# One chunk of an FFN's sums given to GpSimd, three buffers for the hidden planes, and a reordered last third, in a one-block vision transformer

## The chip, the core and the metric

One NeuronCore of a Trainium2 chip runs the whole program. The metric is the device time in microseconds (us) of one execution. The engines are named as in the profile: PE (TensorE), DVE (VectorE), ACT (ScalarE), POOL (GpSimd), SP (which issues most DMAs). Each works through its own queue in program order; semaphores tie the queues together.

## The reference

32 images of 96 x 96 are cut into 36 patches each; with two class tokens this makes T = 38 tokens of width 256, 1216 in all. Everything is fp32.

```
h = concat(cls_tok, class_token, patches @ W.T + b) + pos        # 1216 x 256
n = layernorm(h)
q, k, v = (n @ w_lat) @ w_heads for each of q, k, v              # latent width 64, 16 heads of 16
h = h + softmax(causal(q k^T / 4)) v @ w_proj + b_proj
s = layernorm(h) @ Win + bin_                                    # width M = 64
g = sum over 16 inner units of relu(s * W1 + b1) * W2, + b2      # per token and per column of M
out = h + g @ Wout + bout
```

## The kernel before

The tokens lie in 10 tiles of up to 128 (`TS`, `TN`: tile 8 has 116, tile 9 has 76). Attention works on 16 units u of two images each (76 tokens); two units are one group q. The order on every engine is written out by hand: a function `half(u)` is called for u = 0 to 15 on each of PE, DVE, ACT and POOL, and code ahead of and behind that loop fills and drains the pipeline. Units are interleaved with the patch products and the first layernorm of later tiles and with the projection, second layernorm and FFN of earlier ones.

One unit goes like this. PE: `scores(u)`. DVE: `softmax(u)` (maximum and subtraction). ACT: `exponentials(u)`. PE: `p_transposes(u)`. ACT: `keep_PT(u)`. PE: `attend(u)`. DVE: `weighted_values(u)`. PE: `y_transposes(u)`. ACT: `keep_yT(u)`. Once per group, PE computes `latents(q)`, `queries_keys(q)` and `values(q)`, ACT copies with `keep_lat` and `keep_qk`, and DVE spreads the values with `spread_v` (`Vbd`). `half(u)` on DVE does softmax(u+1) and weighted_values(u); on PE y_transposes(u-1), p_transposes(u), scores(u+1), attend(u). scores(u+1) waits until yT of unit u-1 is copied.

One tile t then goes through `project(t)` (PE), `residual2(t)` with statistics (DVE), `rstd_2(t)` (POOL), `normalize2(t)` (DVE), `xn2_transposes(t)` (PE), `keep_xn2T(t)` (ACT). POOL adds the output bias with `add_bout(t)`.

The FFN works in seven chunks (`CHUNKS`) of one or two tiles: 0 is tile 0, 1 is tiles 1 and 2, 2 is tiles 3 and 4, 3 is tiles 5 and 6, and 4, 5, 6 are tiles 7, 8, 9. The 64 columns, twice (inner units 0 to 7 and 8 to 15), fill 128 partitions, so a chunk has `KH` = 8 planes `hid[:, b, k, :]`. `ffn_in(i)` (PE) and `keep_s(i)` (ACT) make s. For chunks 0 to 3 ACT makes all eight planes in two runs (`hidden(i, low)` and `high`), with one signal of `hid_made` after each run. DVE multiplies by W2 and adds up in `weigh(i, 0)` and `weigh(i, 1)`: two tensor_scalar, six scalar_tensor_tensor, and one addition of the last two planes into g. For chunks 4 to 6 ACT makes planes 0 to 3, DVE 4 and 5, POOL 6 and 7 (`hidden` on each), and `hidden_sum` on PE multiplies by diagonal matrices and sums in PSUM, from where ACT copies with `keep_g`. `ffn_out(t, i)` (PE), `result(t)` (DVE) and a DMA from SP end each tile.

There are two buffers (i % 2) of s and hid. PSUM has 8 banks; banks 0 to 3 serve scores, PT, y and yT; 4 to 7 the rest. `latents(q)` writes bank 6, from which `spread_v(q-1)` reads values, hence the wait of PE for `V_kept`. POOL's queue in halves 12 to 15 holds only rstd_2 and add_bout of tiles 6, 7, 8.

Of the kernel before, what the change touches and what calls it, by code (L numbers as in the profile page):

```python
# [71 lines left out]
def build(nc, xT, wT, table, small_in, att_w_in, ffn_w_in, out):  # L72
    with ExitStack() as ctx:
# [46 lines left out]
        xn, xn2 = sb("xn", [128, NT, D]), sb("xn2", [128, NT, D])  # L120
# [16 lines left out]
        s = sb("s", [128, 2, 256])  # L137
        hid = sb("hid", [128, 2, KH, 256])
# [14 lines left out]
        lqk_ps, lv_ps = bank[:, 6, 0:GT], bank[:, 6, GT:GT + UT]  # L153
# [996 lines left out]
```

## Time and profile before

| | |
|---|---|
| median of 3 runs | 149.23 us (149.22 to 149.93) |
| profiled execution | 149.27 us, span 147.3 us |
| busy share of the span | PE 89%, PE weight loads 67%, DVE 68%, ACT 49%, POOL 31% |
| chain that ended last | PE 62%, DVE 19%, DMA 5%, ACT 4%, issue 4%, POOL 2% |
| DMA | inputs land in the first 25 us; after that the outputs alone |

In the table of stretches each engine has its busy time and, in brackets, its number of instructions; PEld is the weight load of PE, which overlaps its matmuls, and PEclk is the granted clock as a share of 2.4 GHz. In a timeline a line is: start in us, duration in us, engine, line of the kernel, operation, output<-input with shapes, count, and in square brackets the idle time of the engine just before and what ended it. Lines with a count above one merge neighbours, and their durations run from the first start to the last end. A matmul in fp32 shows twice in the count. The last output DMA takes the time between the end of the last DVE operation and the end of the span.

### The profile page before, as it was taken

How to read it: one execution, taken by the hardware profiler on the slowest of the kernel's cores; microseconds unless marked ns; L12 is line 12 of the kernel's file. 1: busy time of each engine (PE TensorE's matmuls, PEld its weight loads, DVE VectorE, ACT ScalarE, POOL GpSimd, SP SyncE). 2: the span in 40 equal slices, each digit the busy share in tenths (PEclk: the TensorE clock that was granted, in tenths of full speed). 3: DMA queues.
4: the chain of work that ended last, by engine and by line, in shares of the span. 5: the costliest groups of instructions: out<-in, count | busy, mean ns of one | idle time of the engine just before them, and what ended most of it. 6: DMA issues, size and time to landing. Idle time of an engine off the chain costs nothing.

```text
span 147.3 us, 3396 instructions
## 1 busy us (share of the span) xinstructions
PE 131.5 (89%) x1330; PEld 98.6 (67%) x1330; DVE 100.2 (68%) x240; ACT 71.6 (49%) x170; POOL 45.8 (31%) x86
## 2 busy tenths in 40 slices
PE   6889999799999999999999999979979896865971
PEld 2468876466876877787677777758756674555960
DVE  3044749657857738696984958397998997688711
ACT  1201141462464287657336434788849855571910
POOL 0127689500623052142204403040404012342910
PEclk9999999999999999999999999999999998799999
DMA  4999996000000000000000010000000102000301
GB/s 128 399 404 403 398 396 238 0 0 4 2 0 4 0 2 4 2 0 4 0 0 4 0 40 0 0 2 4 0 0 4 36 4 102 5 0 0 109 21 33
DMA packets 5255, 10.15 MB, mean 69 GB/s; under 512 B 568, under 2 KB 2168, under 8 KB 5240
## 3 DMA queue, kind: packets, MB, share of 16 engines
q1 hardware_dynamic: 4520, 8.59, 15.5%
q10 hardware_dynamic: 720, 1.35, 2.6%
q8 instruction: 10, 0.16, 0.5%
q14 instruction: 5, 0.04, 0.1%
HBM read 8.69 MB, written 1.25 MB: 67 GB/s over the span
## 4 chain that ended last, share of the span: by engine, by line
PE 62%; DVE 19%; DMA 5%; ACT 4%; issue 4%; POOL 2%; SPq 1%; DVEq 0%; POOLq 0%
PE bank L732 16%; PE bank L820 6%; PE bank L793 6%; PE bank L836 6%; DMA x_sb<-in_xT 5%; DVE hid L598 4%; PE bank L774 4%; PE bank L758 3%; PE bank L747 3%; PE bank L804 3%; PE bank L829 3%; PE bank L787 3%; DVE smax L547 3%; PE bank L863 3%; DVE P L552 2%
## 5 line engine op out<-in xcount | busy, mean ns | idle before, releaser
L732 PE MATMUL bank<-w_tok,x_sb 128*128 128x256 f32 (+2 forms) x120 | 30.2, 390 | 1.1 <-DMA x_sb<-in_xT 0.8
L237 POOL TENSOR_SCALAR ve<-mv 128x1 f32<-128x1 f32 (+2 forms) x20 | 4.5, 224 | 78.7 <-DVE mv L575 41.1
L732 PEld LDWEIGHTS bank<-w_tok,x_sb 128*128 128x128 f32 (+2 forms) x120 | 20.7, 184 | 6.3 <-DMA x_sb<-in_xT 2.0
L388 ACT ACTIVATE P<-P 76x608 f32<-76x608 f32 x16 | 11.4, 710 | 20.8 <-DVE P L552 20.8
L420 ACT ACTIVATE hid<-s,small 128x256 f32<-128x256 f32 (+3 forms) x44 | 20.4, 536 | 1.6 <-DVE g L603 1.5
L547 DVE TENSOR_REDUCE smax<-bank 76x16 f32<-76x608 f32 x16 | 12.4, 778 | 11.0 <-PE bank L793 11.0
L820 PEld LDWEIGHTS bank<-Vbd,PT 114*64 114x64 f32 (+3 forms) x384 | 12.9, 130 | 4.1 <-issue 4.0
L820 PE MATMUL bank<-Vbd,PT 114*64 114x51 f32 (+3 forms) x384 | 14.7, 222 | 0.0
L552 DVE TENSOR_TENSOR P<-bank,smax 76x304 f32<-76x304 f32 x32 | 13.6, 465 | 0.6
L539 DVE TENSOR_TENSOR Vbd<-bank,small 114x512 f32<-114x512 f32 x16 | 10.3, 685 | 3.8 <-PE bank L774 3.8
L531 DVE SCALAR_TENSOR_TENSOR xn<-tok,mv,rstd 128x256 f32<-128x256 f32 (+2 forms) x10 | 8.8, 884 | 5.5 <-POOL rstd L239 5.5
L365 ACT ACTIVATE xnT<-bank 128x256 f32<-128x256 f32 (+2 forms) x10 | 3.8, 375 | 18.1 <-PE bank L740 18.1
L793 PEld LDWEIGHTS bank<-Kz,Qm 64*76 64x76 f32 x256 | 10.0, 144 | 3.7 <-issue 3.7
L836 PE MATMUL bank<-ffn_w,yT 128*128 128x256 f32 (+2 forms) x40 | 12.1, 427 | 0.4 <-ACT yT L398 0.3
L793 PE MATMUL bank<-Kz,Qm 64*76 64x76 f32 x256 | 12.3, 235 | 0.0
L239 POOL TENSOR_TENSOR rstd<-ve,minus_half 128x1 f32<-128x1 f32 (+2 forms) x20 | 11.5, 577 | 1.7
L232 POOL TENSOR_TENSOR tok<-tok 128x256 f32<-128x256 f32 x10 | 8.4, 846 | 8.9 <-DMA tok<-in_table 8.8
L598 DVE SCALAR_TENSOR_TENSOR hid<-hid,small 128x256 f32<-128x256 f32 (+1 forms) x24 | 10.1, 483 | 0.0
L571 DVE TENSOR_TENSOR tok<-bank,tok 128x256 f32<-128x256 f32 (+2 forms) x10 | 4.2, 422 | 7.3 <-PE bank L836 7.3
L394 ACT ACTIVATE PT<-bank 114x456 f32<-114x456 f32 x16 | 8.8, 549 | 0.7 <-PE bank L804 0.2
L804 PE MATMUL bank<-small,P 76*114 76x76 f32 (+1 forms) x96 | 9.1, 230 | 0.0
L774 PE MATMUL bank<-att_w,lat_v 64*114 64x256 f32 x64 | 8.9, 397 | 0.0
(71 smaller groups left out, 227.5 us busy)
## 6 DMA issues: line engine op xcount, KB each, us to landing
x_sb<-in_xT SPq DMA_DIRECT2D x9, 384.0 KB, 11.3
tok<-in_table SPq DMA_DIRECT2D x9, 256.0 KB, 11.1
out<-tok SPq DMA_DIRECT2D x8, 128.0 KB
ffn_w<-in_ffn_w SPq DMA_DIRECT2D x1, 768.0 KB, 10.8
w_tok<-in_wT ACTq DMA_DIRECT2D x2, 256.0 KB, 4.2
att_w<-in_att_w ACTq DMA_DIRECT2D x1, 448.0 KB, 7.3
x_sb<-in_xT SPq DMA_DIRECT2D x2, 192.0 KB, 4.4
tok<-in_table ACTq DMA_DIRECT2D x1, 256.0 KB, 5.2
```

The source lines that it names most:

```text
L239: pool.tensor_tensor(r[0:n, t:t + 1], ve[0:n, t:t + 1], minus_half[0:n, :], ALU.pow).then_inc(done, 1)
L388: act.activation(P[:, u % 2], P[:, u % 2], ACT.Exp, scale=SCALE).then_inc(exp_done, 1)
L420: last = act.activation(hid[:, i % 2, k, 0:n], s[:, i % 2, 0:n], ACT.Relu, bias=fb1[:, k:k + 1], scale=fw1[:, k:k + 1])
L547: dve.tensor_reduce(smax[:, u % 2], scores_in(u), AX_X, ALU.max).then_inc(max_done, 1)
L552: dve.tensor_tensor(P[:, u % 2, :, 4 * h:4 * h + 4, :], scores_in(u)[:, h].rearrange("p (b n) k -> p b n k", b=UI), smax[:, u % 2, h, :].r ...
L598: dve.scalar_tensor_tensor(hid[:, b, k, 0:n], hid[:, b, k, 0:n], fw2[:, k:k + 1], hid[:, b, k - 2, 0:n], ALU.mult, ALU.add).then_inc(weigh ...
L732: last = mm(tile_in(dst, t), x_sb[:, t, k, 0:n], w_tok[:, k, :], start=(k == 0), stop=(k == KC - 1))
L774: last = mm(bank[0:S3 * T, 6 + i, b * D:(b + 1) * D], lat_v[rows, q, b, :, :].rearrange("p g t -> p (g t)"), wvh[rows, :], start=True, sto ...
L793: last = mm(dst[:, h, 4 * b + 2 * c:4 * b + 2 * c + 2, :].rearrange("p a k -> p (a k)"), Qm[rows, q % 2, c, i, :, :].rearrange("p a t -> p ...
L804: last = pe.transpose(PT_in(u)[0:n * T, at:at + 2 * T], P[:, u % 2, b, s0:s0 + n, :].rearrange("p s k -> p (s k)"), ident[0:UT, 0:UT])
L820: last = mm(y_in(u)[64 * b:64 * b + wide, hh:hh + n, :].rearrange("p h d -> p (h d)"), PT[0:n * T, u % 2, at:at + wide], Vbd[0:n * T, q % ...
L836: last = mm(tile_in(dst, t), yT[:, c, TS[t]:TS[t] + TN[t]], wproj[:, c, :], start=(c == 0), stop=(c == DC - 1))
```

## The change

It has six parts.

1. latents(1) goes to bank 5, and its wait for `V_kept` moves behind it, to queries_keys(1).
2. Three buffers of s and hid (i % 3); waits for free buffers follow. xn2 shares the storage of xn.
3. Every plane that ACT makes has its own signal, and `weigh` and `hidden_sum` wait for each plane. hidden_sum takes the planes in the order 0, 1, 4, 5, 2, 3, 6, 7.
4. Chunk 2 leaves DVE: POOL multiplies two blocks of four planes by W2 (128x1024 elements each, `weigh`), adds them (`fold`, 128x1024), then 128x512 and 128x256 (`fold_on`), with `g2_made` as signal.
5. weigh(1, 1) on DVE moves from half 11 to the end of half 12, behind residual2(6).
6. Behind the loop, hidden(5) goes ahead of weigh(3, 1), hidden_sum(5) ahead of the ffn_outs of chunk 3, result and ffn_out of tile 4 move behind the loop, result(1) and ffn_out(1) move down, and the last tiles use other banks.

```diff
-        xn, xn2 = sb("xn", [128, NT, D]), sb("xn2", [128, NT, D])
+        xn = sb("xn", [128, NT, D])
-        s = sb("s", [128, 2, 256])
-        hid = sb("hid", [128, 2, KH, 256])
+        s = sb("s", [128, 3, 256])
+        hid = sb("hid", [128, 3, KH, 256])
...
-        lqk_ps, lv_ps = bank[:, 6, 0:GT], bank[:, 6, GT:GT + UT]
+        def lqk_in(q):
+            return bank[:, 5 if q == 1 else 6, 0:GT]
...
@@ POOL
+            def weigh(i, part):
+                n, b, rows = CN[i], i % 3, slice(4 * part, 4 * part + 4)
+                pool.wait_ge(hid_made, KH * i + 4 * part + 4)
+                pool.tensor_tensor(hid[:, b, rows, 0:n], hid[:, b, rows, 0:n],
+                                   fw2[:, rows].unsqueeze(2).to_broadcast([128, 4, n]), ALU.mult).then_inc(weighed2, 1)
+
+            def fold(i):
+                n, b = CN[i], i % 3
+                pool.wait_ge(weighed2, 2)
+                pool.tensor_tensor(hid[:, b, 0:4, 0:n], hid[:, b, 0:4, 0:n], hid[:, b, 4:8, 0:n],
+                                   ALU.add).then_inc(weighed2, 1)
+
+            def fold_on(i):
+                n, b = CN[i], i % 3
+                pool.wait_ge(weighed2, 3)
+                pool.tensor_tensor(hid[:, b, 0:2, 0:n], hid[:, b, 0:2, 0:n], hid[:, b, 2:4, 0:n],
+                                   ALU.add).then_inc(weighed2, 1)
+                pool.wait_ge(weighed2, 4)
+                first = TS[CHUNKS[i][0]]
+                pool.tensor_tensor(g[:, first:first + n], hid[:, b, 0, 0:n], hid[:, b, 1, 0:n],
+                                   ALU.add).then_inc(g2_made, 1)
...
                 if u == 13:
+                    weigh(2, 0)
+                    weigh(2, 1)
+                    fold(2)
                     add_bout(6)
                 if u == 14:
+                    fold_on(2)
                     rstd_2(7)
@@ ACT
                 for k in ks:
-                    last = act.activation(hid[:, i % 2, k, 0:n], s[:, i % 2, 0:n], ACT.Relu,
-                                          bias=fb1[:, k:k + 1], scale=fw1[:, k:k + 1])
-                if i < SHARED or ks[-1] == ACT_K - 1:
-                    last.then_inc(hid_made, 1)
+                    act.activation(hid[:, i % 3, k, 0:n], s[:, i % 3, 0:n], ACT.Relu,
+                                   bias=fb1[:, k:k + 1], scale=fw1[:, k:k + 1]).then_inc(hid_made, 1)
...
             keep_s(5)
+            hidden(5, most)
+            keep_xn2T(9, 0)
             keep_g(4, 1)
-            keep_xn2T(9, 0)
-            hidden(5, most)
             keep_s(6, 3)
+            keep_g(5, 7)
             hidden(6, most)
-            keep_g(5, 4)
-            keep_g(6, 7)
+            keep_g(6, 5)
@@ DVE
                 if u == 13:
-                    result(1, 4)
                     normalize2(6)
                 if u == 14:
+                    result(1, 4)
                     residual2(7, 6)
...
                     weigh(1, 0)
-                    weigh(1, 1)
                 if u == 12:
                     residual2(6)
-                if u == 13:
-                    weigh(2, 0)
-                    weigh(2, 1)
+                    weigh(1, 1)
                 if u == 14:
                     result(3)
-                    result(4, 4)
...
+            result(4, 4)
             normalize2(8)
             weigh(3, 0)
             residual2(9, 0)
             hidden(4)
+            hidden(5)
             normalize2(9)
             weigh(3, 1)
-            hidden(5)
+            hidden(6)
@@ PE
             def queries_keys(q):
                 pe.wait_ge(lat_kept, 2 * q + 2)
+                if q == 1:
+                    pe.wait_ge(V_kept, 1)
...
-            pe.wait_ge(V_kept, 1)
+            pe.wait_ge(xnT_kept, 4)
             latents(1)
...
```

On DVE, around the end of half 12 and half 13, before: BN_AGGR ends residual2(6), Vbd is spread_v(7), L587 is result(1), xn is normalize2(6), smax is softmax(14).

```order
L575 BN_AGGR mv<-st 128x2 [waits st2_done]
L539 TENSOR_TENSOR Vbd<-bank,small 114x32x16 [waits y_done,V_done]
L539 TENSOR_TENSOR Vbd<-bank,small 114x32x16
L587 TENSOR_TENSOR tok<-bank,tok 128x256 [waits h2b_made,o_done]
L580 SCALAR_TENSOR_TENSOR xn<-tok,mv,rstd 128x256 [waits rstd2_done]
L547 TENSOR_REDUCE smax<-bank 76x16 [waits S_done]
```

And now, with L628 and L633 as weigh(1, 1):

```order
L604 BN_AGGR mv<-st 128x2 [waits st2_done]
L628 SCALAR_TENSOR_TENSOR hid<-hid,small 128x256 [waits weighed,hid_made] x4
L633 TENSOR_TENSOR g<-hid 128x256 [waits weighed]
L568 TENSOR_TENSOR Vbd<-bank,small 114x32x16 [waits y_done,V_done]
L568 TENSOR_TENSOR Vbd<-bank,small 114x32x16
L609 SCALAR_TENSOR_TENSOR xn<-tok,mv,rstd 128x256 [waits rstd2_done]
L576 TENSOR_REDUCE smax<-bank 76x16 [waits S_done]
```

Five operations of weigh(1, 1) now stand ahead of normalize2(6), and result(1) no longer does.

On POOL, from add_bout(5) to rstd_2(7), before:

```order
L255 TENSOR_TENSOR tok<-tok,boutb 128x256 [waits h2_made]
L237 TENSOR_SCALAR ve<-mv 128x1 [waits mv2_done]
L239 TENSOR_TENSOR rstd<-ve,minus_half 128x1 [waits ve2_done]
L255 TENSOR_TENSOR tok<-tok,boutb 128x256 [waits h2_made]
L237 TENSOR_SCALAR ve<-mv 128x1 [waits mv2_done]
L239 TENSOR_TENSOR rstd<-ve,minus_half 128x1 [waits ve2_done]
```

And now, from rstd_2(6) on:

```order
L244 TENSOR_TENSOR rstd<-ve,minus_half 128x1 [waits ve2_done]
L279 TENSOR_TENSOR hid<-hid,small 128x1024 [waits hid_made] x2
L285 TENSOR_TENSOR hid<-hid 128x1024 [waits weighed2]
L260 TENSOR_TENSOR tok<-tok,boutb 128x256 [waits h2_made]
L291 TENSOR_TENSOR hid<-hid 128x512 [waits weighed2]
L295 TENSOR_TENSOR g<-hid 128x256 [waits weighed2]
L242 TENSOR_SCALAR ve<-mv 128x1 [waits mv2_done]
L244 TENSOR_TENSOR rstd<-ve,minus_half 128x1 [waits ve2_done]
```

rstd_2(7) has five more operations ahead of it, and the first of them waits for planes that ACT makes.

On DVE behind the loop, from hidden(4) to hidden(6), before (L614 and L617 are hidden, xn is normalize2(9), L598 and L603 are weigh(3, 1), L587 are results):

```order
L614 TENSOR_SCALAR hid<-s,small 128x128 [waits g_made,s_kept]
L614 TENSOR_SCALAR hid<-s,small 128x128
L617 TENSOR_SCALAR hid<-hid 128x2x128 [waits hidd_affine]
L580 SCALAR_TENSOR_TENSOR xn<-tok,mv,rstd 76x256 [waits rstd2_done]
L598 SCALAR_TENSOR_TENSOR hid<-hid,small 128x256 [waits weighed,hid_made]
L598 SCALAR_TENSOR_TENSOR hid<-hid,small 128x256 [waits weighed] x3
L603 TENSOR_TENSOR g<-hid 128x256 [waits weighed]
L614 TENSOR_SCALAR hid<-s,small 128x116 [waits g_made,s_kept]
L614 TENSOR_SCALAR hid<-s,small 128x116
L617 TENSOR_SCALAR hid<-hid 128x2x116 [waits hidd_affine]
```

And now:

```order
L644 TENSOR_SCALAR hid<-s,small 128x128 [waits g_made,s_kept]
L644 TENSOR_SCALAR hid<-s,small 128x128
L647 TENSOR_SCALAR hid<-hid 128x2x128 [waits hidd_affine]
L644 TENSOR_SCALAR hid<-s,small 128x116 [waits g2_made,s_kept]
L644 TENSOR_SCALAR hid<-s,small 128x116
L647 TENSOR_SCALAR hid<-hid 128x2x116 [waits hidd_affine]
L609 SCALAR_TENSOR_TENSOR xn<-tok,mv,rstd 76x256 [waits rstd2_done]
L628 SCALAR_TENSOR_TENSOR hid<-hid,small 128x256 [waits weighed,hid_made] x4
L633 TENSOR_TENSOR g<-hid 128x256 [waits weighed]
```

hidden(5) now waits for g2_made in place of the g of chunk 3 and stands ahead of normalize2(9). On POOL hidden(5) keeps its place and has the same new wait.

## Rows read from the trace of the kernel before

**Rows 1.** Stretches: busy us (instructions) of PE, PEld, DVE, ACT, POOL; PEclk.

```profile
34.00:96.00 62.00, 61.64 (x708) 46.34 (x708) 44.20 (x104) 31.95 (x78) 16.13 (x30) 1.00 0.01 4
96.00:120.50 24.50, 21.98 (x290) 16.89 (x290) 22.49 (x57) 19.31 (x43) 4.68 (x9) 1.00 0.02 7
120.50:123.80 3.30, 1.87 (x19) 1.36 (x14) 3.23 (x10) 0.86 (x2) 1.48 (x3) 1.00 0.14 45
123.80:127.10 3.30, 3.30 (x30) 2.18 (x28) 1.29 (x5) 2.66 (x6) 0.00 (x0) 0.50 0.23 79
```

**Rows 2.** Timeline of PE: start, duration, line, operation, count, idle before.

```profile
27.18 0.78 PE L747 MATMUL bank<-xnT,att_w 128*128 128x152 f32 x4 [0.96 <-DVE Vbd L539]
...
108.32 0.41 PE L844 MATMUL bank<-small,xn 128*128 128x128 f32 x2 [1.10 <-DVE xn L580]
...
109.48 1.13 PE L836 MATMUL bank<-ffn_w,yT 128*128 128x256 f32 x4
...
113.85 0.44 PE L844 MATMUL bank<-small,xn 128*128 128x128 f32 x2
...
115.47 1.10 PE L851 MATMUL bank<-xn2T,ffn_w 128*128 128x256 f32 x4 [0.36 <-ACT xn2T L404]
...
117.41 1.10 PE L836 MATMUL bank<-ffn_w,yT 128*128 128x256 f32 x4 [0.27 <-ACT yT L398]
...
119.84 0.89 PE L820 MATMUL bank<-Vbd,PT 114*64 114x51 f32 x24
...
123.22 0.40 PE L829 MATMUL bank<-small,y 102*128 102x102 f32 x2 [1.43 <-DVE y L563]
...
124.09 2.02 PE L836 MATMUL bank<-ffn_w,yT 128*116 128x256 f32 x4
126.05 1.40 PE L820 MATMUL bank<-Vbd,PT 114*64 114x51 f32 x24
```

**Rows 3.** Timeline of DVE.

```profile
21.62 1.74 DVE L531 SCALAR_TENSOR_TENSOR xn<-tok,mv,rstd 128x256 f32<-128x256 f32 x1
...
104.39 2.93 DVE L598 SCALAR_TENSOR_TENSOR hid<-hid,small 128x256 f32<-128x256 f32 x6
...
107.70 0.48 DVE L580 SCALAR_TENSOR_TENSOR xn<-tok,mv,rstd 128x256 f32<-128x256 f32 x1
...
111.71 1.29 DVE L539 TENSOR_TENSOR Vbd<-bank,small 114x512 f32<-114x512 f32 x2
...
116.70 2.46 DVE L598 SCALAR_TENSOR_TENSOR hid<-hid,small 128x256 f32<-128x256 f32 x6
...
120.88 0.78 DVE L547 TENSOR_REDUCE smax<-bank 76x16 f32<-76x608 f32 x1
```

**Rows 4.** Timeline of POOL.

```profile
21.18 1.90 POOL L286 TENSOR_TENSOR diag<-small 128x1024 f32<-128x1024 f32 x1
...
104.91 0.94 POOL L255 TENSOR_TENSOR tok<-tok,boutb 128x256 f32<-128x256 f32 x1
...
112.68 0.73 POOL L255 TENSOR_TENSOR tok<-tok,boutb 128x256 f32<-128x256 f32 x1
```

**Rows 5.** Timeline of ACT: planes 0 to 3, then 4 to 7, of chunk 2.

```profile
110.41 2.06 ACT L420 ACTIVATE hid<-s,small 128x256 f32<-128x256 f32 x4
...
112.98 2.07 ACT L420 ACTIVATE hid<-s,small 128x256 f32<-128x256 f32 x4
```

**Rows 6.** Timelines of DVE, PE and POOL, the end.

```profile
133.88 1.66 DVE L598 SCALAR_TENSOR_TENSOR hid<-hid,small 128x256 f32<-128x256 f32 x4
...
136.15 1.53 PE L873 MATMUL bank<-ffn_w,g 128*128 128x256 f32 x6 [1.65 <-DVE g L603]
136.19 1.03 POOL L265 TENSOR_SCALAR hid<-s,small 128x116 f32<-128x116 f32 x2 [2.74 <-DVE g L603]
...
141.10 1.90 PE L863 MATMUL bank<-hid,diag 128*128 128x76 f32 x16
...
144.08 0.42 DVE L587 TENSOR_TENSOR tok<-bank,tok 76x256 f32<-76x256 f32 x1 [2.36 <-PE bank L873]
```

More of the change, by code:

```diff
@@ L407, in keep_s @@
                 act.wait_ge(s_done, i + 1)
-                act.activation(s[:, i % 2, 0:CN[i]], bank[:, src, 0:CN[i]], ACT.Identity,
+                act.activation(s[:, i % 3, 0:CN[i]], bank[:, src, 0:CN[i]], ACT.Identity,
                                bias=fbin[:, 0:1]).then_inc(s_kept, 1)
@@ L710, in _ @@
             hidden(4)
+            hidden(5)
             normalize2(9)
             weigh(3, 1)
-            hidden(5)
+            hidden(6)
             result(5, 4)
-            result(6, 7)
+            result(6, 6)
             result(7, 2)
-            hidden(6)
-            result(8, 6)
-            result(9, 5)
+            result(8, 1)
+            result(9, 0)
         @blk.tensor
@@ L853, in ffn_in, with hidden_sum @@
                 last.then_inc(s_done, 1)
-            def hidden_sum(i, dst, ks=range(KH)):
-                if ks[0] == 0 or i < SHARED:
-                    pe.wait_ge(hid_made, 2 * i + 1 + ks[0] // 4 if i < SHARED else SHARED + i + 1)
-                for k in ks:
-                    if k == ACT_K and i >= SHARED:
-                        pe.wait_ge(hidd_made, i - SHARED + 1)
-                    if k == DVE_K and i >= SHARED:
-                        pe.wait_ge(hidp_made, i - SHARED + 1)
-                    last = mm(bank[:, dst, 0:CN[i]], diag[:, k, :], hid[:, i % 2, k, 0:CN[i]],
+            def hidden_sum(i, dst):
+                made, late = KH * SHARED + ACT_K * (i - SHARED), i - SHARED + 1
+                for k in (0, 1, 4, 5, 2, 3, 6, 7):
+                    if k < ACT_K:
+                        pe.wait_ge(hid_made, made + k + 1)
+                    elif k < DVE_K:
+                        pe.wait_ge(hidd_made, late)
+                    else:
+                        pe.wait_ge(hidp_made, late)
+                    last = mm(bank[:, dst, 0:CN[i]], diag[:, k, :], hid[:, i % 3, k, 0:CN[i]],
                               start=(k == 0), stop=(k == KH - 1))
-                if ks[-1] == KH - 1:
-                    last.then_inc(g_done, 1)
+                last.then_inc(g_done, 1)
             def ffn_out(t, i, dst=5):
-                if i < WEIGHED:
+                if i < 2:
                     pe.wait_ge(g_made, i + 1)
+                elif i == 2:
+                    pe.wait_ge(g2_made, 1)
+                elif i == 3:
+                    pe.wait_ge(g_made, 3)
                 else:
-                    pe.wait_ge(gt_made, i - WEIGHED + 1)
+                    pe.wait_ge(gt_made, i - SHARED + 1)
                 mm(tile_in(dst, t), g[:, TS[t]:TS[t] + TN[t]], wout[:], start=True, stop=True).then_inc(o_done, 1)
@@ L998, in half @@
                     ffn_out(3, 2)
-                    pe.wait_ge(o_made, 3)
-                    ffn_out(4, 2, 4)
                 if u == 1:
@@ L1013, in half @@
                     ffn_in(3)
+                    ffn_out(1, 1, 4)
                 if u == 15:
@@ L1026, in _ @@
                 half(u)
+            pe.wait_ge(o_made, 3)
+            ffn_out(4, 2, 4)
             y_transposes(LAST)
```

73 lines of the change are left out of this document (36 added, 37 removed).

## The prediction

> **What bounds the kernel now.** I read the page's first part, then busy time in stretches, then the timelines of the engines from 97 us on. TensorE (PE) has the highest busy share of the page, so the question is where it waits. From 34 to 96 us it is busy for 61.64 of 62 us, so nothing that another engine does there can show. From 96 to 120.5 us it is busy 21.98 of 24.5, from 120.5 to 123.8 only 1.87 of 3.3, while VectorE (DVE) is busy 22.49 and 3.23 [rows 1]. So there are three regions: a start in which PE waits once for DVE (0.96 us at 27.18) [rows 2], a long middle bound by PE, and a last third in which DVE and PE wait for each other in turn. The change touches the first and the third.
>
> One more thing has to be seen. PE's granted clock is 1.00 up to 123.8 us, 0.50 (1.2 GHz) until 127.1, then 1.00 again [rows 1]. It fell 0.7 us after an idle stretch of 1.43 us (ahead of 123.22); the 1.10 us ahead of 108.32 was followed by no fall [rows 2]. In the slow stretch the projection of tile 8 took 2.02 us (that of tile 6 took 1.13) and the 24 matmuls of attend(15) 1.40 where those of attend(14) took 0.89: together 1.4 us, with the transposes some 1.5 [rows 2].
>
> **The lock between DVE and POOL.** A DVE operation with two inputs in SBUF does not run beside POOL. The normalisation at 21.62 takes 1.74 us, while POOL multiplies 128x1024 elements from 21.18 for 1.90 us [rows 3, 4]; the same shape takes 0.48 at 107.70. The six scalar_tensor_tensor at 104.39 take 2.93 us with a POOL addition of 0.94 among them; the six at 116.70 take 2.46 with none [rows 3, 4]. So POOL gets in behind the running DVE operation, and the next DVE operation of this kind stands until POOL is through. Operations that read one input from PSUM (spread_v 1.29 for two, scores) keep their time. The Trainium skill ("SBUF — State Buffer", Who interferes with whom) says the same: two SBUF inputs against a GpSimd instruction that reads SBUF, exclusive for the whole instruction. That rule speaks against this change, and the trace bears it out with the 1.74 us.
>
> **The change, part by part**, in times of the trace before.
>
> Latents of group 1 in bank 5: latents(1) no longer waits for V_kept, whose last work is DVE's Vbd. PE gains the 0.96 us at 27.18 [rows 2], since xnT_kept is long there. queries_keys(1) now has the wait, but it also waits for ScalarE's (ACT) copy of these latents, which would end at 28.0, after DVE is through at 27.1. The middle is PE-bound [rows 1], so the gain arrives: **-0.95** (bounds 0 and -0.96).
>
> weigh(1,1) behind residual2(6): normalize2(5) at 107.70 no longer stands behind all eight planes. It is ready at about 106.3, before scores(13) ends at 107.2, so PE's 1.10 us of idle ahead of 108.32 goes (scores(13) ends at 108.32-1.10). project(6) ends at 109.5 instead of 110.6, softmax(13) starts 0.8 earlier, and with it ACT's hidden(2, low) at 109.6 instead of 110.41 and the high half at 112.2 instead of 112.98 [rows 2, 5].
>
> Now the lock. residual2(6) takes 1.1 us (from the end of project(6) to Vbd at 111.71 [rows 2, 3]), so DVE starts weigh(1,1) at 110.6: four planes of 0.41 and the sum of 0.43, by itself to 112.7. ACT has planes 0 to 3 of chunk 2 at 109.6+2.06 = 111.65 [rows 5], and POOL starts weigh(2,0), two-input, 128x1024, the shape and the kind of access of the diag row: 1.90 us [rows 4]. It gets in behind the third plane at 111.85, to 113.75. DVE's fourth plane ends at 114.05, its sum g at 114.5. Planes 4 to 7 are ready at 114.2, so POOL goes on behind g: weigh(2,1) 114.5 to 116.4. spread_v (not locked out) ends at 115.7; normalize2(6) stands until about 116.25 and ends at 116.7. Before it ended at 113.73, since the transposes of tile 6 started at 113.85 [rows 2].
>
> On PE xn2_transposes(6) stands in front of attend(13) and all behind it. scores(14) is over at 113.0 (it waits for ACT's yT, behind hidden), so PE is idle for 3.75 us, to 116.8: 2.95 later than before. From there PE took from 113.85 to 119.84 to be through scores(15); 0.36 and 0.27 of that are waits which now are covered [rows 2], and 0.44 for ffn_out(1), which now stands here, is added: 5.8 us, to 122.6. residual2(7) follows project(7), so softmax(15) starts at 122.75 instead of 120.88 [rows 3]. The 3.45 us of weigh(2) that DVE no longer does are what makes this 1.87 and not more. y_transposes(14) is late by the same: **+1.85**. POOL is no further cause: fold(2) 116.7 to 118.9 (2.2 us, between 1.90 and four times the 0.73 of 256 elements; bound 2.9), add_bout 0.7, fold_on 1.2 and 0.7, so g2_made at 121.6, with ffn_out(3) wanting it at 123.5 and rstd_2(7) at 122.4. That cover is 0.8 us for rstd_2(7) and goes if the fold takes 2.9.
>
> The clock. An idle stretch of 3.75 us is over twice the one that was followed by a fall. I take a fall here, with the price of the one in the trace: **+1.5** (0 to 1.6). The projection of tile 8, with 1.1 us idle ahead of it instead of 1.43, then runs at 1.00: 2.02 becomes 1.05, **-1.0** (bound 0).
>
> The end. From normalize2(8) on the order is new: hidden(5) ahead of weigh(3,1) on DVE, the buffer of chunk 5 being free. hidden_sum(5), 2.0 us, moves into the 1.65 us in which PE waits ahead of 136.15 [rows 6]. But POOL's hidden(5), with add_bout(9), comes from 136.19 to 133.5, just beside normalize2(9), four planes of weigh(3,1) (1.66 us [rows 6]) and the sum: 2.6 us of DVE with two SBUF inputs against 2.6 us of POOL that reads SBUF. Taking turns, g(3) is made at 138.5 (before 136.0, without the lock 136.45). Then PE: ffn_out 5, 6 and 7 of 1.5 to 140.05, hidden_sum(6) of 1.9 to 142.0 (ACT's planes of chunk 6, 1.5 us from 138.55, lie under the ffn_outs), the copy of g 0.3, ffn_out(9) 0.6, result(9) 0.42: 143.45 instead of 144.50 [rows 6]. **-1.05** (bounds -2.15 without the lock, 0 if POOL holds DVE for a microsecond more). The other order of planes, the banks 6, 1 and 0 and ffn_out(4), which lies before y_transposes(15) while DVE still works on y, cost nothing on this path; where their cover is gone ffn_out(4) costs 0.4. A signal per plane adds no work on ACT: its bound is the 0.02 us of issue between dependent operations, four times a chunk, under 0.1.
>
> **The sum** is made against the profiled execution, 149.27 us, of which the span is 147.3; the median of the runs is 149.23, so no correction. 149.27 - 0.95 + 1.85 + 1.5 - 1.0 - 1.05 = **149.6**: a change that gains some 2 us and gives them back in one stall.
>
> **Rivals.**
> - *The clock holds.* For it: 1.10 and 1.65 us of idle were followed by no fall [rows 2, 6]; against it the length of the new gap. 149.6 - 1.5 = 148.1.
> - *The lock does not bite*, because POOL comes when DVE is between its operations, or DVE goes first. normalize2(6) then ends at 114.45 and softmax(15) starts at 120.6, 0.28 earlier than before; the end gives 2.15. 149.27 - 0.95 - 0.28 - 2.15 = 145.9. Against it are both collisions in the trace [rows 3, 4]; what speaks for it is that POOL's start hangs on ACT.
> - *POOL wins twice* (the slower side). It decides at a multiplication of about 2.15 us: then planes 4 to 7 are ready before DVE's g, POOL takes the lock first, g ends at 116.95, spread_v at 118.2, and normalize2(6) stands behind fold(2) as well, to 119.5. That is 2.8 us more: 152.4. From rows the multiplication lies between 1.90 and four times 0.73, 2.9. The Trainium skill ("GPSIMD Engine Reference", Elementwise — side-by-side cycle accounting) gives 4497 ns for an addition of 2048 elements; half of that, 2.25 us, is an estimate that would bring this rival about, against the trace's 1.90.
> - *The start's 0.95 us does not arrive*, or is eaten by a wait for the copy of the latents: 150.6. That would also be the change not doing what it says.
>
> **Chances.** Forecast 0.36, clock holds 0.18, lock does not bite 0.16, POOL wins twice 0.19, start's gain lost 0.11. By 0.5% (0.75 us, about what a measurement of this kernel can tell from no change) the bounds are 148.5 and 150.0. The forecast's own spread, 148.2 to 150.8, splits 0.06 faster, 0.20 same, 0.10 slower; the clock case 0.14 and 0.04; the lock case 0.16 faster; POOL twice 0.19 slower; the last 0.04 same, 0.07 slower. Faster 0.36, same 0.28, slower 0.36. The range takes in all but the case without the lock and what lies beyond POOL twice, under 2 in 10: 147.0 to 152.4.
>
> **What would show it.** Right: no PE idle ahead of latents(1); a DVE scalar_tensor_tensor of weigh(1,1) that ends about 2 us late beside POOL's 128x1024; the normalisation of tile 6 behind POOL's second multiplication; PE idle for 3 to 4 us ahead of the transposes of tile 6, and a clock of 0.50 behind it; g(3) at least 2 us later after normalize2(9) than its own 2.1 us of work. Wrong: a weigh(1,1) that takes 2.1 us beside POOL, or an idle stretch ahead of those transposes of under 2 us. Then the time is nearer 146. A multiplication over 2.15 us on POOL makes it over 151.

## The result, and the profile after

The changed kernel takes 150.76 us (median of 5, 150.48 to 152.33) against 149.23 us: ratio 1.0129, 95% interval 1.0068 to 1.0190. A second comparison gave 1.0162 (1.0108 to 1.0216). It is slower by 1.9 to 2.4 us. The forecast was 149.6, which is no change beyond 0.5%; the range, 147.0 to 152.4, held.

The profiled execution took 152.33 us, the slowest of the five; its span is 150.5 (before 149.27 and 147.3). It started 0.82 us later, ahead of anything that the change touches: scores(0) starts at 23.36 us instead of 22.54. So stretches are compared below, not absolute times. The start and the last third in PE's timeline of the changed kernel (L816 is scores, L774 latents, L858 y_transposes, L873 xn2_transposes, L849 attend, L880 ffn_in, L865 project, L893 hidden_sum, L906 ffn_out):

```profile
23.36 0.42 PE L816 MATMUL bank<-causal_bf,ident_bf 76*76 76x304 bf16 x2 [0.18 <-ACT Qm L409]
...
26.88 0.68 PE L774 MATMUL bank<-xnT,att_w 128*128 128x152 f32 x4
...
32.90 0.39 PE L858 MATMUL bank<-small,y 102*128 102x102 f32 x2 [0.16 <-DVE y L592]
...
106.73 0.44 PE L873 MATMUL bank<-small,xn 128*128 128x128 f32 x2
...
116.12 0.69 PE L873 MATMUL bank<-small,xn 128*128 128x128 f32 x2 [3.44 <-DVE xn L609]
116.74 1.50 PE L849 MATMUL bank<-Vbd,PT 114*64 114x51 f32 x24
118.16 2.07 PE L880 MATMUL bank<-xn2T,ffn_w 128*128 128x256 f32 x4
...
124.63 0.89 PE L849 MATMUL bank<-Vbd,PT 114*64 114x51 f32 x24
...
127.10 0.39 PE L858 MATMUL bank<-small,y 102*128 102x102 f32 x2 [0.95 <-DVE y L592]
...
127.97 1.09 PE L865 MATMUL bank<-ffn_w,yT 128*116 128x256 f32 x4
...
136.01 1.60 PE L893 MATMUL bank<-hid,diag 128*128 128x128 f32 x12 [1.03 <-DVE hid L647]
...
140.14 0.70 PE L893 MATMUL bank<-hid,diag 128*128 128x116 f32 x4 [0.92 <-POOL hid L273]
```

The 1.10 us of idle ahead of tile 5's transposes [rows 2] is gone: the row at 106.73 has no wait. A wait of 3.44 us for DVE's xn now stands ahead of tile 6's. Behind it attend and ffn_in take much longer than at full clock, 1.50 for 0.89 and 2.07 for 1.10. Stretches show the clock, in the columns of [rows 1]:

```profile
34.00:96.00 62.00, 61.73 (x722) 46.65 (x721) 44.20 (x105) 31.61 (x77) 16.12 (x30) 1.00 0.01 4
112.70:115.80 3.10, 0.00 (x0) 0.00 (x0) 3.10 (x4) 1.11 (x3) 2.71 (x2) 0.98 0.00 0
115.80:122.50 6.70, 6.38 (x42) 5.23 (x43) 2.92 (x7) 2.14 (x5) 5.05 (x4) 0.50 0.01 2
122.50:130.00 7.50, 6.47 (x88) 4.91 (x87) 5.13 (x13) 5.31 (x12) 1.48 (x3) 1.00 0.15 52
```

The granted clock is 0.50, its lower level of 1.2 GHz, for 6.7 us from 115.8 on; before it was so for 3.3 us [rows 1]. The 0.98 of the row before says that it fell shortly before the wait ended. Why DVE is late, DVE first, then POOL:

```profile
110.10 1.65 DVE L628 SCALAR_TENSOR_TENSOR hid<-hid,small 128x256 f32<-128x256 f32 x4
111.79 2.00 DVE L633 TENSOR_TENSOR g<-hid 128x256 f32<-128x256 f32 x1
113.72 1.27 DVE L568 TENSOR_TENSOR Vbd<-bank,small 114x512 f32<-114x512 f32 x2
114.91 1.15 DVE L609 SCALAR_TENSOR_TENSOR xn<-tok,mv,rstd 128x256 f32<-128x256 f32 x1
...
137.31 1.66 DVE L628 SCALAR_TENSOR_TENSOR hid<-hid,small 128x256 f32<-128x256 f32 x4
139.00 0.42 DVE L633 TENSOR_TENSOR g<-hid 128x256 f32<-128x256 f32 x1
...
144.84 0.99 DVE L616 TENSOR_TENSOR tok<-bank,tok 116x256 f32<-116x256 f32 x2 [1.35 <-PE bank L906]
```

```profile
111.36 2.15 POOL L279 TENSOR_TENSOR hid<-hid,small 128x1024 f32<-128x1024 f32 x1
113.89 1.90 POOL L279 TENSOR_TENSOR hid<-hid,small 128x1024 f32<-128x1024 f32 x1 [0.38 <-ACT hid L451]
115.86 2.41 POOL L285 TENSOR_TENSOR hid<-hid 128x1024 f32<-128x1024 f32 x1
...
118.92 1.25 POOL L291 TENSOR_TENSOR hid<-hid 128x512 f32<-128x512 f32 x1
120.26 0.73 POOL L295 TENSOR_TENSOR g<-hid 128x256 f32<-128x256 f32 x1
...
136.38 2.73 POOL L270 TENSOR_SCALAR hid<-s,small 128x116 f32<-128x116 f32 x2
```

The four planes of weigh(1,1) took 1.65 us, as by themselves. POOL's first multiplication is recorded from 111.36 on, and at that moment the fourth plane was running, as the row of this plane alone shows:

```profile
111.28 0.48 DVE L628 SCALAR_TENSOR_TENSOR hid<-hid,small 128x256 f32<-128x256 f32 x1
```

So the sum g behind it was the operation that had to wait. It took 2.00 us instead of 0.42 and ended when POOL's multiplication did, at 113.5 by POOL and 113.8 by DVE. normalize2(6) took 1.15 beside the second multiplication.

The profiled executions stretch by stretch. The starts and ends are those of the rows above, of [rows 2, 6], and of these two of the kernel before:

```profile
22.54 0.42 PE L787 MATMUL bank<-causal_bf,ident_bf 76*76 76x304 bf16 x2 [0.19 <-ACT Qm L378]
...
33.30 0.39 PE L829 MATMUL bank<-small,y 102*128 102x102 f32 x2 [0.16 <-DVE y L563]
```

| stretch | before | after | difference | forecast |
|---|---|---|---|---|
| scores(0) to y_transposes(0) | 10.76 | 9.54 | -1.22 | -0.95 |
| to xn2_transposes(6) | 80.55 | 83.22 | +2.67 | +2.95 |
| to attend(14) | 5.99 | 8.51 | +2.52 | +1.31 (-0.19, clock +1.5) |
| to y_transposes(14) | 3.38 | 2.47 | -0.91 | -0.91 |
| to the end of result(9) | 21.28 | 18.73 | -2.55 | -2.05 |
| to the end of the span | 2.8 | 4.7 | +1.9 | 0 |
| sum | | | +2.4 | +0.35 |

The forecast column is the prediction's terms cut at the same places: 2.95, -0.19 and -0.91 are its +1.85. The late start adds 0.8 to the span's 3.2. The +2.4 lies at the upper of the two measured ratios. Two rows of the table carry the miss: the slow clock, and the stretch behind the last DVE operation. What SP waits for at the end of the program (total, count, longest), before and then after:

```profile
SPq L73 <- DMA out<-tok: 2.1, 1, 2.1
```

```profile
SPq L73 <- DMA out<-tok: 4.0, 1, 4.0
```

Stretches of 1 us at the end of the changed kernel; the last two columns are the busy share of the DMA engines and GB/s:

```profile
144.00:145.00 1.00, 1.00 (x7) 0.60 (x6) 0.16 (x1) 0.23 (x1) 0.00 (x0) 1.00 0.78 270
...
146.00:147.00 1.00, 0.00 (x0) 0.00 (x0) 0.00 (x0) 0.00 (x0) 0.00 (x0) 1.00 0.22 59
147.00:148.00 1.00, 0.00 (x0) 0.00 (x0) 0.00 (x0) 0.00 (x0) 0.00 (x0) 1.00 0.27 80
```

The outputs of tiles of 128 rows move at 270 GB/s on 0.78 of the engines' time. The last two, of 116 and 76 rows, move at up to 80 GB/s on 0.27 of it, which is some four of 16 engines. In the kernel before, result(8) ended at 141.7 and result(9) at 144.5, and each had its own 2 us. Now both come in one row of 0.99 us, and the DMA engines stay at this low rate for over 3 us.

### The profile page after: what moved, and what is told of

Read it like the earlier page. It is cut to its first block, busy times and chain, and to the rows that moved or that the text cites. A ratio compares the mean times of both kernels' runs of the same rounds, so it can differ in the third digit from the quotient of the medians.

```text
span 150.5 us, 3404 instructions
## 1 busy us (share of the span) xinstructions
PE 133.0 (88%) x1330; PEld 100.6 (67%) x1330; DVE 98.8 (66%) x231; ACT 71.5 (47%) x170; POOL 56.2 (37%) x91
## 3 DMA queue, kind: packets, MB, share of 16 engines
HBM read 8.69 MB, written 1.25 MB: 66 GB/s over the span
## 4 chain that ended last, share of the span: by engine, by line
PE 68%; DVE 9%; ACT 6%; DMA 5%; POOL 5%; issue 3%; SPq 1%; POOLq 0%; DVEq 0%
PE bank L759 17%; PE bank L849 6%; PE bank L822 6%; DMA x_sb<-in_xT 5%; PE bank L865 5%; PE bank L787 4%; PE bank L833 4%; PE bank L774 3%; PE bank L803 3%; PE bank L880 3%; PE bank L858 3%; PE bank L816 3%; ACT hid L451 3%; PE bank L906 2%; POOL hid L270 2%
## 5 line engine op out<-in xcount | busy, mean ns | idle before, releaser
L759 PE MATMUL bank<-w_tok,x_sb 128*128 128x256 f32 (+2 forms) x120 | 30.8, 398 | 1.3 <-DMA w_tok<-in_wT 0.7
L759 PEld LDWEIGHTS bank<-w_tok,x_sb 128*128 128x128 f32 (+2 forms) x120 | 21.4, 190 | 6.3 <-DMA x_sb<-in_xT 1.7
L849 PEld LDWEIGHTS bank<-Vbd,PT 114*64 114x64 f32 (+3 forms) x384 | 13.0, 130 | 4.0 <-issue 3.9
L849 PE MATMUL bank<-Vbd,PT 114*64 114x51 f32 (+3 forms) x384 | 14.8, 223 | 0.0
L865 PE MATMUL bank<-ffn_w,yT 128*128 128x256 f32 (+2 forms) x40 | 11.4, 407 | 0.2
L429 ACT ACTIVATE yT<-bank 128x152 f32<-128x152 f32 x16 | 4.8, 297 | 8.6 <-PE bank L858 8.6
```

The lines of the kernel that those rows point to most:

```text
L759: last = mm(tile_in(dst, t), x_sb[:, t, k, 0:n], w_tok[:, k, :], start=(k == 0), stop=(k == KC - 1))
L849: last = mm(y_in(u)[64 * b:64 * b + wide, hh:hh + n, :].rearrange("p h d -> p (h d)"), PT[0:n * T, u % 2, at:at + wide], Vbd[0:n * T, q % ...
L865: last = mm(tile_in(dst, t), yT[:, c, TS[t]:TS[t] + TN[t]], wproj[:, c, :], start=(c == 0), stop=(c == DC - 1))
```

## The experiments

The theory after this comparison: the lock between DVE and POOL makes normalize2(6) late, the long idle of PE brings a longer slow clock, and the two together eat the gains at the start and at the end. Rivals: the shift of weigh(1,1) alone does it; the new end costs; POOL's chunk is simply late. The experiments were measured in three groups, each with its own runs of the kernel before: 148.72 us (35 runs), 149.35 (17) and 148.93 (11). Ratios are to those.

**Part 1 alone**, in the kernel before: latents(1) in bank 5, the wait for V_kept moved to queries_keys(1).

```diff
-        lqk_ps, lv_ps = bank[:, 6, 0:GT], bank[:, 6, GT:GT + UT]
+        def lqk_in(q):
+            return bank[:, 5 if q == 1 else 6, 0:GT]
...
+                if q == 1:
+                    pe.wait_ge(V_kept, 1)
...
-            pe.wait_ge(V_kept, 1)
+            pe.wait_ge(xnT_kept, 4)
             latents(1)
```

> The kernel before with part 1 alone: latents(1) in bank 5, its wait for V_kept moved to queries_keys(1). Theory (the middle is bound by PE, so the wait saved at the start arrives at the end): no idle ahead of the matmuls of latents(1), every PE event from 30 to 95 us earlier by 0.9 to 1.0 against the end of the first patches, and 148.3 us for 149.2. Rival (the gain is eaten by the next wait): 149.2, with a new idle stretch on PE before 35 us.

147.81 us, ratio 0.9921 (0.9886 to 0.9955): 1.2 us gained. PE's row of latents(1) has no wait any more:

```profile
26.20 0.68 PE L752 MATMUL bank<-xnT,att_w 128*128 128x152 f32 x4
```

scores(0) to y_transposes(0) is 22.67 to 32.21 us, 9.54 as in the changed kernel. The start's gain is real, and larger than the 0.9 to 1.0 us that was expected.

**The idle filled**: the changed kernel with 14 matmuls, read by nobody, ahead of tile 6's transposes.

```diff
                 if u == 13:
+                    pe.wait_ge(xn2T_kept, 6)
+                    for _ in range(FILL):
+                        mm(bank[:, 4, :], warm_in[:, 0:128], warm_in[:], start=True, stop=True)
                     xn2_transposes(6)
```

> The changed kernel with 14 matmuls bf16 of 128x512 into bank 4, whose results nobody reads, ahead of the transposes of tile 6, where PE stood idle for 3.4 us. They compute nothing of the output; they only keep PE at work in the stall. Theory (the stall costs twice, by itself and by the clock that falls to 0.50 behind it): the lock's waits stay (DVE's sum g of chunk 1 about 2.0 us, normalize2(6) about 1.1), the clock stays at 1.00 from 110 to 125 us, and the time falls by 2.5 to 2.7 us to about 148.2. Rival (the clock fell for another reason, or the time lost is all in the stall): the clock still falls, 150.8 or more.

148.53 us, 0.9982 (0.9947 to 1.0018). The lock is as it was, the clock is not. DVE's row first, then PE's:

```profile
110.50 2.00 DVE L634 TENSOR_TENSOR g<-hid 128x256 f32<-128x256 f32 x1
```

```profile
111.32 3.19 PE L1027 MATMUL bank<-warm_in 128*128 128x512 bf16 x14
114.83 0.44 PE L874 MATMUL bank<-small,xn 128*128 128x128 f32 x2 [0.31 <-DVE xn L610]
...
120.65 0.89 PE L850 MATMUL bank<-Vbd,PT 114*64 114x51 f32 x24
```

From tile 6's transposes to attend(14) it now takes 5.82 us, the 5.8 that the prediction had worked out for full clock. In the profile of the changed kernel it took 8.51: there the fall costs **2.7 us**. Between the ratios lie 0.015 to 0.018, 2.2 to 2.7 us, the same size. The price is not the same in every execution: with the same orders on PE and DVE up to here, the stretch took 8.17 us in the second profile of the changed kernel and 7.83 in that of the cut outputs below, where the clock had fallen earlier, 1.7 and 2.5 us before PE's wait ended. A part of the slow time then lies in the wait, where it costs nothing.

**Chunk 2 on DVE again**: the changed kernel without POOL's weigh, fold and fold_on. The waits that named them name DVE's sums again; everything else stands.

```diff
 (POOL)
                 if u == 13:
-                    weigh(2, 0)
-                    weigh(2, 1)
-                    fold(2)
                     add_bout(6)
                 if u == 14:
-                    fold_on(2)
                     rstd_2(7)
 (DVE)
+                if u == 13:
+                    weigh(2, 0)
+                    weigh(2, 1)
```

> The changed kernel with chunk 2 weighed on DVE again, at the end of half 13 as in the kernel before; POOL does none of it, all else of the change stays. Theory (the loss is POOL's lock on DVE and the fall of the clock behind it; start and end gain 0.95 and 1.1 to 1.6): the sum g of chunk 1 takes 0.42 for 2.0, PE idles about 1.2 us ahead of the transposes of tile 6, softmax(15) starts 0.8 later than in the kernel before less the start's gain, 147.0 to 147.9 us. Rival (the new place of weigh(1,1), or the new order at the end, is at fault): 149.5 or more.

147.95 us, 0.9943 (0.9907 to 0.9978), faster than the kernel before. DVE's and PE's rows:

```profile
110.67 0.83 DVE L624 TENSOR_TENSOR g<-hid 128x256 f32<-128x256 f32 x1
```

```profile
113.15 0.44 PE L864 MATMUL bank<-small,xn 128*128 128x128 f32 x2 [1.59 <-DVE xn L600]
```

PE's wait shrinks from 3.44 to 1.59, but the clock still falls behind it (0.51 from 114.2 to 117.6), and tile 6's transposes to attend(14) take 7.49 us for 8.51. Between the ratios of the changed kernel and this one lie 2.8 to 3.3 us: that is what POOL's chunk costs with all that follows from it. The sum g takes 0.83 and not the expected 0.42, since POOL's add_bout(6) (0.98) now stands beside it, and PE's wait is 1.59 for the expected 1.2.

**POOL's multiplications in pieces**: eight of 128x256 instead of two of 128x1024.

```diff
-                pool.tensor_tensor(hid[:, b, rows, 0:n], hid[:, b, rows, 0:n],
-                                   fw2[:, rows].unsqueeze(2).to_broadcast([128, 4, n]), ALU.mult).then_inc(weighed2, 1)
+                for k in range(4 * part, 4 * part + 4):
+                    pool.tensor_tensor(hid[:, b, k, 0:n], hid[:, b, k, 0:n],
+                                       fw2[:, k:k + 1].to_broadcast([128, n]), ALU.mult).then_inc(weighed2, 1)
```

> The changed kernel with POOL's two multiplications of 128x1024 cut into eight of 128x256; the same is computed. Theory (POOL holds the shared port for one instruction, and DVE gets in between two): the sum g of chunk 1 takes at most 0.42 + 0.73 = 1.15 us instead of 2.00, normalize2(6) at most 1.2 us, PE idle ahead of the transposes of tile 6 1.5 to 2.2 us; POOL needs 2 us more for chunk 2 (5.8 for 3.8), so ffn_out(3) may have to wait up to 1.5 us; 148.3 to 150. Rival (POOL's whole row of queued operations goes ahead of DVE): g takes 2 to 3 us and the time is 151 or more.

149.02 us, 1.0008 (0.9972 to 1.0045). DVE's rows, then POOL's and PE's:

```profile
110.86 0.72 DVE L634 TENSOR_TENSOR g<-hid 128x256 f32<-128x256 f32 x1
...
112.70 0.78 DVE L610 SCALAR_TENSOR_TENSOR xn<-tok,mv,rstd 128x256 f32<-128x256 f32 x1
```

```profile
110.44 5.23 POOL L280 TENSOR_TENSOR hid<-hid,small 128x256 f32<-128x256 f32 x8
```

```profile
113.53 0.44 PE L874 MATMUL bank<-small,xn 128*128 128x128 f32 x2 [1.78 <-DVE xn L610]
```

DVE waits for at most one piece: g 0.72 for 2.00. The eight cost POOL 5.23 us for 4.05, and PE's wait halves. POOL is as busy beside g as before, so engines that merely slow each other would have left g as it was. The wait follows the length of POOL's single instruction, as a lock held for a whole instruction would have it. In this profile the clock was at its lower level twice, from 114.2 to 117.6 and again from 124.4 to 127.9.

**The last outputs cut**: 112 of tile 8's 116 rows and 64 of tile 9's 76 go by SP, the rest by ACT's queue.

```diff
+WHOLE = {8: 112, 9: 64}
...
+                n = WHOLE.get(t, TN[t])
-                sp.dma_start(out[TS[t]:TS[t] + TN[t]], tok[0:TN[t], t, 0, :]).then_inc(o_out, 16)
+                sp.dma_start(out[TS[t]:TS[t] + n], tok[0:n, t, 0, :]).then_inc(o_out, 16)
...
+            for t, n in WHOLE.items():
+                act.wait_ge(o_made, t + 1)
+                act.dma_start(out[TS[t] + n:TS[t] + TN[t]], tok[n:TN[t], t, 0, :]).then_inc(o_out, 16)
```

> The changed kernel with the output DMAs of the last two tiles cut: SP writes 112 of the 116 rows of tile 8 and 64 of the 76 of tile 9, ACT's queue the other 4 and 12. In the profile of the changed kernel DVE ends at 145.8 and the span at 150.5, 4.7 us later (2.8 in the kernel before), and the last two outputs move at 70 to 90 GB/s where those of 128 rows move at 260. Theory (two short outputs made 0.5 us apart go one behind the other at that low rate, and give back 1 to 1.9 us of what the new order wins): DVE's end as before, the span 3.3 us or less behind it, the time lower by 1.0 to 1.8 us. Rival (the 4.7 us are fixed latency): no change, within 0.3 us.

149.63 us, 1.0024 (0.9986 to 1.0062): 1.6 to 2.1 us under the changed kernel's ratios. SP's last wait is 2.3 us for 4.0:

```profile
SPq L74 <- DMA out<-tok: 2.3, 1, 2.3
```

The edit changes two things: the numbers of rows, and the use of a second queue. The two small parts are only 16 KB, and the large parts themselves became faster, which speaks for the rows. A stretch of half a microsecond of this run, in the same columns:

```profile
145.00:145.50 0.50, 0.00 (x0) 0.00 (x0) 0.00 (x0) 0.00 (x0) 0.00 (x0) 1.00 0.63 182
```

No run separates the two. In this profile, too, the clock fell twice: from 112.4 to 119.3, and from 126.0 to 129.5, 0.8 us behind a wait of PE of 0.95. The projection of tile 8 took 1.98 us there.

**weigh(1, 1) back in half 11**, on top of the third experiment.

```diff
                     weigh(1, 0)
+                    weigh(1, 1)
                 if u == 12:
                     residual2(6)
-                    weigh(1, 1)
```

> The changed kernel with chunk 2 on DVE (as in e3_chunk2_dve) and weigh(1,1) back in half 11: the order of halves 11 to 13 on DVE is that of the kernel before, the start and the end are the new ones. Theory (moving weigh(1,1) gains 1.1 us on PE ahead of tile 5 and costs 0.9 to 1.6 ahead of tile 6, so it is worth nothing by itself and sets up the clock's fall): PE idle 1.1 ahead of the transposes of tile 5 and none ahead of those of tile 6, 147.2 to 147.8 us, 0 to 0.7 below e3_chunk2_dve. Rival (its new place is worth its 1.1 us): 148.5 or more.

146.88 us, 0.9859 (0.9818 to 0.9900). PE waits 1.10 us ahead of tile 5's transposes, as before the change, and nowhere ahead of tile 6's; the clock stays at 1.00 to the end of the span. The time is 0.3 us under the expected range.

```profile
107.63 0.41 PE L864 MATMUL bank<-small,xn 128*128 128x128 f32 x2 [1.10 <-DVE xn L600]
```

So even without POOL's chunk the new place of weigh(1,1) costs 1.2 us (0.9943 against 0.9859, from two groups of runs): it takes away one wait that no fall follows and makes a longer one that a fall follows.

**The repairs together**: chunk 2 on DVE, 7 filling matmuls, and the cut outputs.

> e3_chunk2_dve (chunk 2 on DVE) with 7 unread matmuls ahead of the transposes of tile 6, in the 1.6 us in which PE waits, and the cut output DMAs of f1_split. Theory (the two costs are independent of each other and of the lock): the clock stays at 1.00 from 110 to 125 us, worth 1.3 of e3's 147.95, and the outputs 0.5 to 1.0: 145.6 to 146.2 us. Rival (the clock falls elsewhere instead, as it did in the kernel before at 123.8): 147 or more.

146.03 us, 0.9795 (0.9758 to 0.9832), as expected; the profile shows the clock at 1.00 throughout.

**Gaps in DVE's row**: in the changed kernel each plane of weigh waits for the plane just before it.

```diff
-                        dve.wait_ge(weighed, chain + k - 1)
+                        dve.wait_ge(weighed, chain + k)
```

> The changed kernel, in which every scalar_tensor_tensor of weigh on DVE waits for the one just before it and not for the one before that; DVE's queue then has a gap of some hundredths of a microsecond between two. Theory (POOL gets the port only where DVE has a gap: with its own four in a row DVE kept POOL's second tensor_scalar of hidden(5) off for 1.8 us at 137): the two tensor_scalar of POOL take 1.8 us or less for 2.73, the four operations of weigh(3,1) beside them 2.0 or more for 1.66. Rival (DVE keeps POOL off with or without gaps): 2.7 us or more on POOL, and on DVE only 4 x 0.05 us more. The time says little: within 0.5 us of the changed kernel.

150.83 us, 1.0109 (1.0058 to 1.0161). The time stays; who waits turns round. DVE's rows, then POOL's:

```profile
109.00 3.68 DVE L628 SCALAR_TENSOR_TENSOR hid<-hid,small 128x256 f32<-128x256 f32 x4
112.71 0.42 DVE L633 TENSOR_TENSOR g<-hid 128x256 f32<-128x256 f32 x1
...
135.35 2.70 DVE L628 SCALAR_TENSOR_TENSOR hid<-hid,small 128x256 f32<-128x256 f32 x4
```

```profile
110.45 1.95 POOL L279 TENSOR_TENSOR hid<-hid,small 128x1024 f32<-128x1024 f32 x1
...
134.43 1.54 POOL L270 TENSOR_SCALAR hid<-s,small 128x116 f32<-128x116 f32 x2
```

The two places say different things. At the end, POOL's pair takes 1.54 us for 2.73. Its second tensor_scalar, one input in SBUF, is through 0.15 us behind the first gap in DVE's row; in the changed kernel it was through 0.15 us behind the last of four planes with no gap between them. So there an unbroken row of DVE operations kept POOL off. In the middle, POOL's multiplication came while the third plane was running, and blocked the fourth (3.68 us for 1.65, some 0.6 of which are the gaps themselves); in the changed kernel it came during the fourth and blocked g. Both times it got in behind the operation that was running, and no gap is needed for that. The kernel before has the same with POOL's addition, which came at 104.91 [rows 4], during the second plane of a row without gaps, and blocked the third:

```profile
105.18 0.95 DVE L598 SCALAR_TENSOR_TENSOR hid<-hid,small 128x256 f32<-128x256 f32 x1
```

Why an unbroken row keeps POOL's tensor_scalar off and not its tensor_tensor was not tested. In this profile the clock was at 0.51 for only 3.5 us, behind a wait of 3.65.

**The best parts.** Chunk 2 and weigh(1,1) where they were, the outputs cut, no filling; then the same with the gap in weigh(3, ...) alone.

> f2_weigh1_back (chunk 2 on DVE, weigh(1,1) back in half 11) with the output DMAs of the last two tiles cut as in f1_split, and nothing else. Theory (the outputs cost the same wherever the kernel gets to its end): span 3.0 us or less behind DVE's last operation for 3.7, and 0.6 to 1.0 us below f2's 146.88: 145.9 to 146.3 us. Rival (the outputs of f2 are not late enough to matter): 146.7 or more.

145.44 us, 0.9776 (0.9742 to 0.9811). Against the same kernel with whole outputs (0.9859) the cut gives 1.2 us, more than the 0.6 to 1.0 expected; SP's last wait is 1.4 us for 3.0.

> g1_back_split, in which the planes of weigh(3,1), and only they of chunks 0 to 3, wait for the one just before, as in f4_gaps. Theory (the gaps let POOL's hidden(5) in, so PE no longer waits 0.9 us for planes 6 and 7 in hidden_sum(5), at the price of a later g of chunk 3): from the transposes of tile 8 to DVE's end 13.2 us for 13.55, and 0.2 to 0.5 us below g1. Rival (the later g takes the place of the wait): the same as g1 or up to 0.5 above.

145.11 us, 0.9758 (0.9725 to 0.9790), the fastest of all. POOL's pair in the end takes 1.54 us, and PE no longer waits for its planes (0.92 without the gap):

```profile
131.84 1.54 POOL L269 TENSOR_SCALAR hid<-s,small 128x116 f32<-128x116 f32 x2
```

The intervals of these two overlap, so what the gap alone gives, 0.3 us, is not settled by the times. The two profiles fit it: from tile 8's transposes to DVE's end it is 13.19 us for 13.54.

**The changed kernel again.**

> The changed kernel once more, unchanged, beside the kernel before on this chip. Theory: 1.0 to 1.3% above the kernel before; the stretch at a clock of 0.50 behind the stall of 3.4 us lasts either 3.4 or 6.8 us (both lengths are in the profiles so far), and DVE's sum g of chunk 1 takes 2.0 us again. Rival (the first measurement was of a start that was 0.8 us late): within 0.5%.

151.7 us (149.85 to 152.32), 1.0162 (1.0108 to 1.0216), with the same rows. The slow stretch is 6.8 us long again, from 114.2 to 121.0:

```profile
111.50 2.00 DVE L633 TENSOR_TENSOR g<-hid 128x256 f32<-128x256 f32 x1
```

```profile
115.83 0.69 PE L873 MATMUL bank<-small,xn 128*128 128x128 f32 x2 [3.44 <-DVE xn L609]
```

**How typical the slow stretch is** can be read from the mean granted clock of every run: (1 - clock) x 2 x span is the time at the lower level. It counts the stretch behind PE's last matmul too, where a low clock costs nothing: up to 2.9 us in these profiles. The kernel before had none to 11.7 us, median 3.5 in each of the three groups (one run with 17.8 left out). The changed kernel had 7.1 to 13.2 in all 11 runs. With the cut outputs alone it was 3.8 to 11.8, median 6.8, so a short fall occurs with these orders as well. With the filling it was 0 to 3.5, so the filling doesn't always prevent a fall; with weigh(1,1) back, 0 to 0.6.

## Why the prediction was right and wrong

- **Start, -0.95**: measured -1.22, and 1.2 by the part alone. Right mechanism, the term was 0.27 too small. Only the wait of 0.96 was counted. Without it latents(1) starts 0.17 before the recorded end of the matmuls ahead of it (26.88 against 27.05), and takes 0.68 for 0.78.
- **Tile 5's wait of 1.10 us goes**: right.
- **The lock and its place, +1.85**: right in kind and nearly in size. PE's wait was 3.44 for 3.75, and tile 6's transposes were late by 2.67 for 2.95. The rule held too, that POOL gets in behind the running DVE operation. Only the moment was 0.2 us off: POOL's multiplication came 1.26 us behind the start of weigh(1,1) for 1.05, during the fourth plane and not the third, and blocked g in place of the fourth plane. The sum is alike because one POOL instruction blocks one DVE operation either way, as the run with gaps shows.
- **The Trainium skill ("SBUF — State Buffer", Who interferes with whom)** on the exclusive lock: the trace agrees, with 2.00 for 0.42 and, cut in pieces, 0.72.
- **POOL's prices**: multiplication 1.90, as taken from the diag row; 2.15 for the one that started beside DVE's row. fold 2.41 for 2.2, fold_on 1.25 and 0.73. g of chunk 2 was made at 121.0, and ffn_out(3) did not wait for it. The rival *POOL wins twice* did not come: spread_v and normalize2(6) got in before the fold.
- **The fall of the clock, +1.5**: the failed step. A fall came, as argued, but I took the price of the one in the trace of before, 3.3 us long. This one was 6.7 us long and cost 2.7, 1.2 more than the term and beyond its bound of 1.6; by the other two profiles of these orders it costs 2.0 and 2.35, still beyond it. The upper bound had no reason: one fall in one trace said nothing on the length of another. The rival *the clock holds* did not come. One reading was off as well: the fall in the trace of before came 0.6 us behind the wait (123.8 against 123.22), not 0.7. And part 1 alone, with the same wait of 1.43 at 122.10, kept the full clock until 128.1, so that wait does not always bring a fall.
- **Projection of tile 8 back at full clock, -1.0**: right in this profile, 1.09 for 2.02. It is no certain gain: in the profile with the cut outputs the clock fell just there, and it took 1.98.
- **The end, -1.05**: measured, with the projection's 1.0 taken off, -1.5, for another reason than told. g(3) was not late: DVE's row of normalize2(9), four planes and g ran undisturbed (1.66 and 0.42), and POOL's pair stood instead (2.73 for 1.03). The engines did not take turns, as the prediction had it. PE then waited 0.92 for POOL's planes in hidden_sum(5), where the prediction had it wait for DVE's g.
- **What stood in no step**, a term put at nothing: the outputs. The end order brings result(8) and result(9) 0.57 us apart, and their slow transfers then fall together: +1.9 in the stretch behind DVE (4.7 for 2.8; in the third experiment and with weigh(1,1) back it was 3.7, so +0.9), of which the cut gave back 1.3 to 1.4 in the profiles. The profile of before had the signs, 2.8 us from the last DVE operation to the end of the span for 76 KB. The Trainium skill ("DMA: Bandwidth & Descriptors", Why a DMA increments its semaphore by 16 and not by 1) says that a transfer is spread over the largest number of engines, at most 16, that divides its number of rows: 16 for 128, 112 and 64 rows, 4 for 116 and 76. The busy share of 0.27 and the gain of the cut agree.

The forecast's sum was +0.35 and the profiles gave +2.4: +1.2 from the clock, +1.9 from the outputs, against -0.3 at the start, -0.3 in the stall and -0.5 at the end. So the range held, while the forecast stood on the wrong side of 0.5%. That it held is in part luck: its upper end, 152.4, came from the rival *POOL wins twice*, which did not occur, and left room for two costs that the sum had too small or not at all.

## What to carry to other kernels

Work that moves from DVE to an idle POOL isn't free where DVE has operations with two SBUF inputs there: in this kernel the price was one whole POOL instruction, so look at what is queued behind it, keep it short, or keep it away from the operation for which PE waits. A wait of PE is priced with the slow clock behind it, and that with an upper bound well above what one trace shows: here one and the same order of work paid 2.0 to 2.7 us. When an order at the end is squeezed, check the last transfers as well, by their rows and by the distance between them.

## What the runs showed of the hardware

- POOL's tensor_tensor got in behind the DVE operation that was running, and the next DVE operation with two inputs in SBUF stood until it was through: 2.00 for 0.42 beside 128x1024, 0.95 for 0.48 beside 128x256, in a row without gaps too. POOL's tensor_scalar was kept off by such a row for over a microsecond (a pair of 1.03 us took 2.73; 1.54 with gaps in the row).
- The slow stretches of the clock were 3.3 to 3.5 us or 6.7 to 6.9 us long, with no tie to the length of the wait: 3.4 us behind 1.59, 3.5 behind 3.65, 6.7 behind 3.44. Waits of 0.95 and 1.43 us were followed by a fall in some profiles and not in others. What decides was not found.
- Outputs of 116 and 76 rows moved at up to 80 GB/s, those of 128 rows at 270.
